# Windowed attention and FFN on eight cores: queries and keys staged in short pieces, values projected by token

### What does this kernel compute?

```python
# per layer; 32 heads of 64, window 64, 16 sink keys a head, B=2, L=4096, D=2048
xn = _layernorm(x, axis=-1)
qkv = xn @ Wqkv.T + bqkv                       # q, k, v
q, k = _rope(q), _rope(k)
Kband, Vband = the blocks n-1, n, n+1 of 64 keys around block n of 64 queries
s_band = einsum("bhnqd,bhnkd->bhnqk", Qb, Kband) * scale   # masked: |qpos - kpos| <= 64
s_sink = einsum("bhnqd,hsd->bhnqs", Qb, sinks) * scale
p = softmax(concatenate([s_sink, s_band], axis=-1), axis=-1)
O = einsum(p[..., :S], sinks) + einsum(p[..., S:], Vband)
s = O.reshape(B, L, D) @ Wo.T + bo
gate, up = split(xn @ w_gate_up.T)             # 2 x 8192
g = _silu((_silu(gate) * up) @ w_down.T)
x = x + s * g
```

### What does the change do?

Queries are staged without the zero blocks: `q_bd` is zeroed once, and each transfer writes 32 partitions by sixteen pieces of 128 bytes. Keys are staged as plain rows, in nine pieces of 256 bytes a partition, and GpSimd writes the sink keys straight into `k_f`. Values are computed with the activations as the stationary operand and 256 features of two weight tiles moving, so that they come out by token; VectorE adds a broadcast bias and writes them to `v_t`, and the two transposing transfers a group and their staging tiles are gone. A values unit now holds two token tiles (32 matmuls of 256 columns; the last holds one), so a group has fifteen units, and both values weights are loaded at the start of the next group.

```diff
         O_SNAP, O_G, O_H, O_GSB, O_X = 104448, 110592, 118784, 135168, 200704
         xn = at("xn", O_XN, [128, 16, EXT], BF16)
-        ring = [at(f"ring{i}", O_RING + 4096 * i, [128, 2048], BF16) for i in range(NRING)]
+        blocks = at("ring", O_RING, [128, NRING, 2048], BF16)
+        ring = [blocks[:, i, :] for i in range(NRING)]
+        ring_v = blocks[:, 4:6, :]
         c0 = O_CONST
         bias = at("bias", c0, [128, 64], F32)
         ident = at("id_bf", c0 + 256, [128, 128], BF16)
         masks = at("masks_bf", c0 + 512, [128, 4, 2, 64], BF16)
-        sinkt = at("sinkt_bf", c0 + 2176, [128, 2, NQUAD, NS], BF16)
+        sinkt = at("sinkt_bf", c0 + 2176, [128, 16, NS], BF16)
         sinkn = at("sinkn_bf", c0 + 2688, [NS, 2048], BF16)
         consts = at("consts_sb", c0 + 6784, [128, 4], F32)
...
@@ -106,15 +110,15 @@
         g_sb = at("g_sb", O_GSB, [128, 16, TOK], F32)
 
         rot = [at(f"rot{i}", O_T + 2048 * i, [128, 512], F32) for i in range(8)]
-        st_q = [at(f"st_q{i}", O_G + 4224 * i, [128, 2112], BF16) for i in range(2)]
-        st_k = [at("st_k0", O_H + 14080, [128, NT, 144], BF16), at("st_k1", O_X + 9088, [128, NT, 144], BF16)]
-        ck_t = at("ck_t", O_H + 256, [128, EXT], F32)
-        sk_t = at("sk_t", O_H + 4864, [128, EXT], F32)
-        st_v = [at(f"st_v{i}", O_H + 9472 + 2304 * i, [128, EXT], BF16) for i in range(2)]
+        st_q = [at(f"st_q{i}", O_G + 2048 * i, [128, TOK], BF16) for i in range(2)]
+        st_k = [at("st_k0", O_G + 4096, [128, EXT], BF16), at("st_k1", O_X + 9088, [128, EXT], BF16)]
+        ck_t = at("ck_t", O_H, [128, EXT], F32)
+        sk_t = at("sk_t", O_H + 4608, [128, EXT], F32)
+        vb = [at(f"vb{i}", O_H + 9216 + 1024 * i, [128, 256], F32) for i in range(2)]
         cq_t = at("cq_t", O_S + 16384, [128, TOK], F32)
         sq_t = at("sq_t", O_S + 20480, [128, TOK], F32)
 
-        o_att = O_GSB + 320
+        o_att = O_GSB
         q_bd = [at(f"q_bd{i}", o_att + 26176 * i, [128, 2, 16, 128], BF16) for i in range(2)]
         k_f = [at(f"k_f{i}", o_att + 8192 + 26176 * i, [128, 2, NT, 144], BF16) for i in range(2)]
...
@@ -196,10 +200,10 @@
 
 
         QA, QB, KA, KB, V0, V1 = range(6)
-        order0 = [(KA, 0), (KB, 0), (QA, 0), (QB, 0), (KA, 1), (KB, 1), (V0, 0), (V0, 1), (V1, 0),
-                  (V1, 1), (QA, 1), (QB, 1), (KA, 2), (KB, 2), (V0, 2), (V1, 2)]
+        order0 = [(KA, 0), (KB, 0), (QA, 0), (QB, 0), (KA, 1), (KB, 1), (V0, 0), (V0, 1), (V0, 2),
+                  (QA, 1), (QB, 1), (KA, 2), (KB, 2), (V0, 3), (V0, 4)]
         order1 = [(QA, 0), (QB, 0), (QA, 1), (QB, 1), (KA, 0), (KB, 0), (KA, 1), (KB, 1), (KA, 2),
-                  (KB, 2), (V0, 0), (V0, 1), (V0, 2), (V1, 0), (V1, 1), (V1, 2)]
+                  (KB, 2), (V0, 0), (V0, 1), (V0, 2), (V0, 3), (V0, 4)]
         unit = [(g,) + x for g in range(NQUAD) for x in (order1 if g else order0)]
         is_v = [1 if x[1] >= V0 else 0 for x in unit]
         v_upto = [sum(is_v[:n + 1]) for n in range(len(unit))]
@@ -207,23 +211,23 @@
         end_of = {}
         for n, (g, w, part) in enumerate(unit):
             end_of[g, w] = n
-        NV = 6
+            if w == V0:
+                end_of[g, V1] = n
+        NV = 5
 
         def span(w, part):
             return (HALO + 512 * part, 512) if w in (QA, QB) else (384 * part, 384)
 
 
-        beside = [[] for _ in range(16 * NQUAD)]
+        beside = [[] for _ in range(UQ * NQUAD)]
         step = 0
-        for n in range(16, 16 * NQUAD):
-            if n < 20:
-                continue
-            g, k = n // 16, n % 16
-            beside[n].append(step)
-            step += 1
-            if 2 <= g <= 5 and k == 8:
-                beside[n].append(step)
-                step += 1
+        for g, many in zip(range(1, NQUAD), (12, 17, 17, 17, 17, 16, 16)):
+            first = 4 if g == 1 else 0
+            for k in range(first, UQ):
+                upto = many * (k + 1 - first) // (UQ - first)
+                while step < sum((12, 17, 17, 17, 17, 16, 16)[:g - 1]) + upto:
+                    beside[UQ * g + k].append(step)
+                    step += 1
         assert step == NU - 16
 
...
@@ -266,30 +270,30 @@
                 s.wait_ge(s_comb, 5 * g + (4 if g == 0 else 2))
                 if g >= 2:
                     s.wait_ge(s_sc, 16 * (g - 1))
-            at_q = 0 if j // 2 else 64
+                if g <= 1:
+                    s.wait_ge(s_zst, 3)
             for half in range(2):
-                lo = (j // 2) * 64 + half * 32
-                s.dma_start(out=q_bd[g % 2][lo:lo + 32, j % 2, :, :],
-                            in_=st_q[half][32 * j:32 * j + 32, at_q:at_q + 2048].rearrange(
-                                "p (n c) -> p n c", n=16)).then_inc(s_qst[g % 2], 16)
+                h, lo = j // 2, (j // 2) * 64 + half * 32
+                s.dma_start(out=q_bd[g % 2][lo:lo + 32, j % 2, :, 64 * h:64 * h + 64],
+                            in_=st_q[half][32 * j:32 * j + 32, :].rearrange("p (n q) -> p n q", n=16)
+                            ).then_inc(s_qst[g % 2], 16)
 
         def stage_k(s, g, j):
             if j == 0:
                 s.wait_ge(s_comb, 5 * g + 5)
-                s.wait_ge(s_ks, g + 1)
                 if g >= 2:
                     s.wait_ge(s_sc, 16 * (g - 1))
             for half in range(2):
                 lo = (j // 2) * 64 + half * 32
-                s.dma_start(out=k_f[g % 2][lo:lo + 32, j % 2, :, :],
-                            in_=st_k[half][32 * j:32 * j + 32, :, :]).then_inc(s_kst[g % 2], 16)
-
-        def turn_v(s, g, pp):
-            s.wait_ge(s_vev, NV * g + ((5 + pp) if g == 0 else 3 * (pp + 1)))
+                s.dma_start(out=k_f[g % 2][lo:lo + 32, j % 2, :, 0:128],
+                            in_=st_k[half][32 * j:32 * j + 32, :].rearrange("p (t c) -> p t c", t=NT)
+                            ).then_inc(s_kst[g % 2], 16)
+
+        def load_vb(s, g):
             if g >= 2:
-                s.wait_ge(s_pv, 16 * (g - 1))
-            s.dma_start_transpose(out=v_t[g % 2][:, :, pp * 128:(pp + 1) * 128],
-                                  in_=st_v[pp][:]).then_inc(s_vt[pp], 16)
+                s.wait_ge(s_vev, NV * (g - 1))
+            s.dma_start(out=vb[g % 2][:], in_=d_bv[:, 256 * g:256 * g + 256].to_broadcast([128, 256])
+                        ).then_inc(s_vb[g % 2], 16)
 
         def copy_sinks(s, g):
...
@@ -305,8 +309,7 @@
                         ).then_inc(s_e[g % 2], 16)
 
         def copy_e(s, g):
-            s.wait_ge(s_vt[0], 16 * (g + 1))
-            s.wait_ge(s_vt[1], 16 * (g + 1))
+            s.wait_ge(s_vev, NV * (g + 1))
             s.dma_start(out=e_lo[g % 2][16:80, :, :], in_=v_t[g % 2][0:64, 1:9, :]).then_inc(s_e[g % 2], 16)
             s.dma_start(out=e_hi[g % 2][48:112, :, :], in_=v_t[g % 2][64:128, 0:8, :]).then_inc(s_e[g % 2], 16)
...
@@ -336,6 +339,8 @@
             load_u(s, 3)
             s.dma_start(out=ck_t[:], in_=d_ck).then_inc(s_tab, 16)
             s.dma_start(out=sk_t[:], in_=d_sk).then_inc(s_tab, 16)
+            load_vb(s, 0)
+            load_vb(s, 1)
             for i in range(4, NT):
                 load_u(s, i)
             for j in range(4):
@@ -343,11 +348,9 @@
             for j in range(4):
                 stage_k(s, 0, j)
             copy_sinks(s, 0)
-            turn_v(s, 0, 0)
-            turn_v(s, 0, 1)
             copy_e(s, 0)
-            for n in range(16, 16 * NQUAD):
-                g, k = n // 16, n % 16
+            for n in range(UQ, UQ * NQUAD):
+                g, k = n // UQ, n % UQ
                 for x in beside[n]:
                     tick_sync(s, x)
...
@@ -356,18 +359,14 @@
                     stage_k(s, g, k - 11)
                 if k == 9:
                     copy_sinks(s, g)
-                if k == 15:
-                    turn_v(s, g, 0)
-                if k == 1 and g >= 2:
-                    turn_v(s, g - 1, 1)
-                if k == 3 and g >= 2:
+                if k == 10 and g + 1 < NQUAD:
+                    load_vb(s, g + 1)
+                if k == 2 and g >= 2:
                     copy_e(s, g - 1)
             for q in range(7 * NBLK):
                 for k in ticks_at(q):
                     tick_sync(s, k)
-                    if k == NU - 16:
-                        turn_v(s, NQUAD - 1, 1)
-                    if k == NU - 14:
+                    if k == NU - 15:
                         copy_e(s, NQUAD - 1)
             store_o(s, 15)
...
@@ -418,36 +417,21 @@
         def rope_sum(p, g, m, is_q, part):
 
             lo, ln = (512 * part, 512) if is_q else (384 * part, 384)
+            st = st_q if is_q else st_k
             r = rot[4 * (m % 2):4 * (m % 2) + 4]
             p.wait_ge(s_rope, 2 * (m + 1))
-            if is_q:
-                if g == 0:
-                    p.wait_ge(s_zst, 2)
-                if g >= 1:
-                    p.wait_ge(s_qst[(g - 1) % 2], 128 * ((g - 1) // 2 + 1))
-
```

(144 more changed lines are left out.)

### What does the profiler show before the change?

How to read it: one execution, slowest core, us unless ns; L and a number is a source line. 1 busy time by engine, 2 the same in 40 slices (tenths; PEclk the granted TensorE clock), 3 DMA queues, 4 the chain that set the end, 5 groups by cost and what they waited for, 6 DMA issues and landing times.

```text
span 1881.8 us, 29507 instructions; the slowest of 8 cores (1858.7 to 1881.8 us)
## 1 busy us (share of the span) xinstructions
PE 1774.5 (94%) x9104; PEld 867.7 (46%) x9104; DVE 970.4 (52%) x1580; ACT 447.9 (24%) x1195; POOL 644.5 (34%) x824
## 2 busy tenths in 40 slices
PE   3899989959978999999999999999999999999999
PEld 2556546535533444444444444444444444444444
DVE  5545545634857446445545634644554554554343
ACT  2225545524445102202201201210220220122100
POOL 2245645625646304403412421431440341242000
PEclk9999999979989999999999999999999999999999
DMA  8389999989865444444444444444444444447794
GB/s 222 90 161 171 160 148 170 151 101 167 135 121 102 91 79 84 85 81 89 87 82 78 84 87 79 90 80 77 88 86 80 85 90 79 79 88 151 166 226 153
DMA packets 148935, 212.69 MB, mean 113 GB/s; under 512 B 96928, under 2 KB 99232, under 8 KB 147632
## 3 DMA queue, kind: packets, MB, share of 16 engines
q0 software_dynamic: 37328, 134.53, 42.1%
q1 hardware_dynamic: 111456, 76.29, 19.9%
HBM read 292.26 MB, written 12.58 MB: 162 GB/s over the span
## 4 chain that ended last, share of the span: by engine, by line
PE 75%; SPq 7%; DMA 5%; issue 4%; POOL 3%; DVE 3%; ACT 2%; DVEq 0%; ACTq 0%; POOLq 0%
PE bank L655 36%; PE bank L676 24%; PE bank L580 8%; PE bank L691 6%; SPq L317 4%; DMA k_f<-st_k 3%; SPq L284 2%; DMA p_t<-p_bf 1%; SPq L272 1%; POOL snap L466 1%; POOL snap L468 1%; DMA bias<-bias_pc 1%; PE bank L595 1%; POOL hid L483 1%; ACT xn L945 0%
## 5 line engine op out<-in xcount | busy, mean ns | idle before, releaser
L655 PE MATMUL bank<-xn,ws 128*128 128x512 bf16 x2048 | 466.2, 380 | 6.4 <-ACT snap L1000 4.0
L676 PE MATMUL bank<-hid,ring 128*128 128x512 bf16 x2048 | 443.3, 379 | 4.4 <-POOL hid L483 4.4
L580 PE MATMUL bank<-xn,ring 128*128 128x384 bf16 (+1 forms) x2048 | 391.8, 347 | 6.1 <-ACT xn L945 6.1
L655 PEld LDWEIGHTS bank<-xn,ws 128*128 128x128 bf16 x2048 | 200.0, 98 | 247.4 <-issue 10.6
L676 PEld LDWEIGHTS bank<-hid,ring 128*128 128x128 bf16 x2048 | 199.8, 98 | 247.9 <-issue 8.1
L1000 ACT ACTIVATE snap<-bank 128x512 f32<-128x512 f32 x192 | 113.8, 597 | 770.2 <-PE bank L655 568.6
L580 PEld LDWEIGHTS bank<-xn,ring 128*128 128x128 bf16 x2048 | 199.1, 100 | 159.2 <-issue 23.2
L918 DVE TENSOR_TENSOR g_sb<-g_sb,bank 128x512 f32<-128x512 f32 x224 | 154.0, 688 | 224.2 <-PE bank L676 224.2
L655 PE MATMUL bank<-xs,ring 128*128 128x512 bf16 x1024 | 231.9, 379 | 2.4 <-ACT snap L1000 2.4
L805 DVE TENSOR_TENSOR ws<-ring,ring 128x1024 bf16<-128x1024 bf16 x192 | 167.3, 872 | 74.8 <-PE bank L655 74.2
L466 POOL TENSOR_TENSOR snap<-snap,snap 128x512 f32<-128x512 f32 x64 | 81.4, 1272 | 285.4 <-ACT snap L1000 285.4
(11 more groups left out here) (82 smaller groups left out, 1397.4 us busy)
## 6 DMA issues: line engine op xcount, KB each, us to landing
ring<-wgu_pack POOLq DMA_DIRECT2D x128, 512.0 KB, 5.3
ring<-wd_pack POOLq DMA_DIRECT2D x64, 512.0 KB, 5.5
ring<-wqkv_pack POOLq DMA_DIRECT2D x48, 512.0 KB, 9.7
u_buf<-u_ext SPq DMA_DIRECT2D x9, 1024.0 KB, 14.9
q_bd<-st_q SPq DMA_DIRECT2D x64, 128.0 KB, 7.4
x_buf<-x_feat SPq DMA_DIRECT2D x16, 512.0 KB, 7.9
ring<-wo_pack POOLq DMA_DIRECT2D x16, 512.0 KB, 7.8
out<-r_buf SPq DMA_DIRECT2D x32, 256.0 KB, 5.3
```

The source lines that it names most:

```text
L580: ins = t.matmul(bank[n % 4][:, 0:ln], ring[w][:, kc * 128:(kc + 1) * 128], xn[:, kc, lo:lo + ln], start=(kc == 0), stop=(kc == 15))
L655: ins = t.matmul(bank[bk][:], wt[:, kc * 128:(kc + 1) * 128], x[:, kc, :], start=(first and kc == 0), stop=(kc == 7), skip_group_check=True)
L676: ins = t.matmul(bank[4 + n % 4][:], wt[:, (8 * x + kc) * 128:(8 * x + kc + 1) * 128], hid[:, kc, hf * 512:(hf + 1) * 512], start=(kc == 0 ...
```

### What were the times without the change?

| quantity | before |
|---|---|
| median of three runs | 1882.93 us |
| lowest, highest | 1874.48, 1883.41 us |
| time of the profiled execution | 1883.38 us |
| span of its slowest core | 1881.8 us |
| PE busy | 1774.5 us (94%) |
| DVE, ACT, POOL busy | 52%, 24%, 34% |
| DMA packets, all and under 512 B | 148935, 96928 |
| turned probabilities, issue to landing | 6.2 us |
| `k_f<-st_k`, 64 transfers of 81 KB, issue to landing | 9.8 us |
| `q_bd<-st_q`, 64 transfers of 128 KB, issue to landing | 7.4 us |

### Faster or slower?

Run time went up by 1.6%.

The changed kernel took 1910.36 us (median of 5 runs), the kernel before 1882.93 us: ratio 1.0157, 95% interval 1.0122 to 1.0193. It is slower by about 27 us, where 1870 us and faster had been predicted. The ratios here compare undisturbed runs alone; medians of single kernels further down can hold disturbed ones.

The account below looks back on a forecast made before the run. TensorE is nearly always busy in the attention stage, but transfers were taken to decide, through key waits. From 1883 us, 24 us less for waits and slow clock, plus 11 us for later keys, gave 1870 us, range 1840 to 1910.

Parts of the forecast that it names:

- TensorE's own work stays the same: Attention stage, per group: 96 matmuls of 384 columns become 144 of 256, 15.5 us either way; weight loads do not bound.
- Transfers ease: Attention stage: dropping two turned transfers and half the query bytes outweighs about 6,000 short pieces (6 us) a group.
- Waits fall by 20 us: Attention stage: TensorE's waits for staged keys, 38.0 us in six waits, shrink by 20 us as transfers ease.
- The last keys issued one unit nearer to their use, 11 us: Group's last unit: last keys issued one unit (3 us) nearer their use, costing about 11 us in four groups.
- The strongest way to the other side: SyncE's issuing: short pieces lengthen issues, cost 50 ns each, every group's keys 7 us later, 1925 us; slower overall 0.31.
- Slow clock: Behind the attention stage's key waits: an estimated 8 us of slow clock, of which 4 us would be given back.

### Why was the prediction wrong?

The main cause of the measured 27 us: the short pieces make the last key transfers of a group land late, at a place in the order where TensorE has nothing else to do. Key waits rose from 29.0 to 50.9 us in the mean of the cores. With long pieces in the same order they were 23.4 us and the kernel took 1869.73 us; with the short pieces kept and the key transfers issued in the units 11 and 12 they were 8.5 us and it took 1863.87 us. So either edit takes the whole loss of the changed kernel away. The new order is not needed for a loss: the kernel before with the short pieces alone took 1900.02 us (ratio 1.0104), with 3.9 us more of key waits and 8.4 us more of waits for turned probabilities. By the traces the last keys land late because two loads of weights are in flight with them: beside these the short pieces moved at 20 packets a microsecond, behind them at 586. No run moved the weight loads, so that step is read from traces and not shown by an experiment.

- **TensorE's own work stays the same: nearly right.** A values unit of 32 matmuls with 256 columns took 3.49 us in the chain, where 3.45 had been worked out from 512-column matmuls, so 15.7 us a group against 15.5. Weight loads did not bound it. Over the whole kernel the matmuls took some 2.9 us more at the full clock (mean of cores, worked out from the traces), a tenth of the loss.
- **Transfers ease: right as an average.** In spite of a third more packets under 512 B, the hardware queue's share fell from 19.9% to 16.2%, and a key transfer's median time to landing from 9.8 to 5.0 us. The Trainium skill, in DMA: Bandwidth & Descriptors, Why small descriptors are slow (HBM only), says that transfers from SBUF to SBUF do not suffer the penalty of small descriptors. For the load on the engines the trace agrees (16.2% with the pieces, 17.9% with long ones). The landing of the last transfer, which shares the engines with loads of weights, took 9.42 us with the pieces and 4.48 with long ones at the same place.
- **"Waits fall by 20 us": the step that failed.** They rose by 22. The load of the engines and a median landing were taken for the time that TensorE waits. But it waits mostly at the ends of groups, for the last key transfers of a group, and of these the forecast said only when they are issued. In groups 5 and 6 (counted from 0) they started 4.5 and 3.1 us after TensorE was ready (with long pieces 2.8 and 2.4) and landed 7.6 and 8.5 us later (4.8 and 4.4), beside the loads of weights. Another 4 us of the rise came from the prologue, where eight short query issues in a row took 18.7 us instead of 5.9 and held up the first keys.
- **The last keys issued one unit nearer to their use, 11 us: wrongly charged.** The order with fifteen units costs nothing by itself. With long pieces it gave the ratio 0.9960 to before. The two ticks in the last unit cost nothing either: moved away, the kernel took 1913.81 us.
- **The strongest way to the other side** was that short pieces lengthen each issue, cost 50 ns each, and bring each group's keys 7 us later, for 1925 us. The direction was right, the keys do come later; the reasons hold only in part. A key issue in the median took 0.61 us where it had taken 0.58, and only the prologue's issues grew long; the late landings came with the loads of weights. The size was too large, as only the later groups wait for keys at length: in the first ones the scores of new keys come some units after the group's start. The wait for the keys of group 6 rose from 5.2 to 11.9 us in the mean of the cores, that of group 2 not at all (1.1 us).
- **Slow clock:** expected to give back 4 us, it took 3.8 us more while TensorE worked, as TensorE stops longer (the mean granted clock fell from 0.984 to 0.980). In the stop of core 5 from 458 to 468 us the granted clock was 0.59, and the first scores behind it took 0.51 us; with the keys issued earlier, behind a stop of 0.5 us and at the full clock, they took 0.34.

### What carries over to other kernels?

What a transfer costs is read at the wait that it ends, not from the queues' share or a median landing: ask when the last transfer of a batch is issued against when its reader is ready, and what else moves between its issue and its landing, on every queue. Short pieces can cost the engines less and still lengthen that tail. Before giving pieces up, look whether the transfers can be issued earlier: on the slowest core the keys of group 6 were complete at 457.4 us and the first of their transfers left at 465.1 us, for its place in an in-order queue, and moving the issues forward, an edit of three lines, turned 1.6% slower into 1.0% faster.

### What did the runs show of the hardware?

- Eight transfers of 32 partitions by sixteen pieces of 128 bytes, issued in a row, kept SyncE for 19.45 us, one of them for 9.81; eight of 32 whole rows of 4,096 bytes took 7.70 us. Spread over the units, the median issue hardly differed (0.65 us against 0.59). So the cost of issuing pieces showed only back to back, and there it more than doubled.
- Some 50,000 more small packets than with long pieces did not raise the hardware queue's busy share (16.2% against 17.9%); half of the query bytes went away with them (67.83 MB in that queue against 72.62).
- Beside two loads of weights in 4 KB packets, the other queue, short pieces almost all, moved 100 packets in 5 us (3.8% of the engines, the weights 93.4%), and right behind the loads 586 in 1 us.
